# Attention score units on alternating strip pairs, and the router behind the first expert's gate product

## The edit

Unit jj of a group (0 to 3) took strips 2(jj // 2) and the next, with key index jj % 2: units 0 and 1 on strips 0 and 1, units 2 and 3 on strips 2 and 3. Now it takes strips 2(jj % 2) and the next, with key index jj // 2, so that consecutive units use strips 0, 1 and 2, 3 in turn; the place of each head in `probs` follows. And `route` 0 leaves its place behind `xt` 0 and becomes the first entry of `rest`, so that it comes behind the first `gate`, and the side work after it one place later (17 units of it instead of 16 among 16 products).

```diff
-    plan += ... + st("clamp", 16, 17, 18, 19) + st("xt", 0) + st("route", 0)
-    rest = [st("values", 4) + st("clamp", 20, 21) + st("values_copy", 4) + st("route_rank", 0), st("clamp", 22, 23) + st("route_weigh", 0)]
+    plan += ... + st("clamp", 16, 17, 18, 19) + st("xt", 0)
+    rest = [st("route", 0), st("values", 4) + st("clamp", 20, 21) + st("values_copy", 4) + st("route_rank", 0), st("clamp", 22, 23) + st("route_weigh", 0)]
...
         def score_probs(u):
             g, jj = u // 4, u % 4
             heads = probs[:, g % 2, :, :].rearrange("p (r a) t -> p a r t", a=2)
-            return heads[:, jj % 2, 2 * (jj // 2):2 * (jj // 2) + 2, :]
+            return heads[:, jj // 2, 2 * (jj % 2):2 * (jj % 2) + 2, :]
...
-                        strip = slice(32 * (2 * (jj // 2) + q), 32 * (2 * (jj // 2) + q) + 32)
+                        strip = slice(32 * (2 * (jj % 2) + q), 32 * (2 * (jj % 2) + q) + 32)
                         m = pe.matmul(bank[:, bk + q, S * kc:S * kc + S],
-                                      krows[strip, jj % 2, c, S * b + P * kc:S * b + P * kc + P],
+                                      krows[strip, jj // 2, c, S * b + P * kc:S * b + P * kc + P],
                                       qrows[strip, c, S * b:S * b + S], start=True, stop=True)
```

More of the change, by code:

```diff
@@ L155, in step_order @@
     plan += st("delta_mid", 0) + st("delta_out", 0) + st("score", 18, 19) + st("ln_in", 2) + st("score", 20, 21) + st("ln_root", 2)
-    plan += st("ln_out", 2) + st("score", 22, 23) + st("clamp", 16, 17, 18, 19) + st("xt", 0) + st("route", 0)
-    rest = [st("values", 4) + st("clamp", 20, 21) + st("values_copy", 4) + st("route_rank", 0), st("clamp", 22, 23) + st("route_weigh", 0)]
+    plan += st("ln_out", 2) + st("score", 22, 23) + st("clamp", 16, 17, 18, 19) + st("xt", 0)
+    rest = [st("route", 0), st("values", 4) + st("clamp", 20, 21) + st("values_copy", 4) + st("route_rank", 0), st("clamp", 22, 23) + st("route_weigh", 0)]
     def expert(k, mx=None):
```

## The program it belongs to

```python
scores = jnp.einsum('bhsd,bhtd->bhst', q, k) / scale      # clipped, masked, softmax over t
probs = softmax(clip(scores))
ctx = jnp.einsum('bhst,bhtd->bhsd', probs, v)
x = x + gate * layernorm(rs * (ctx @ Wo.T + bo))
# experts, on the layer-normed x
gate_probas = softmax(h @ gate_w + gate_b)                # 7 routed experts, the top 3 are kept
out = expert(h, Ws1, Wsg, Ws2)                            # the shared expert, silu(h@W1) * (h@Wg) @ W2
out += sum(w_e * expert(h, W1[e], Wg[e], W2[e]) for e in range(7))
```

## The kernel as it stood

| | |
|---|---|
| median of 2 runs | 459.08 us (455.93 and 462.23) |
| profiled execution, its own time | 457.91 us |
| span of the profile | 456.1 us |
| TensorE (PE) busy | 382.1 us, 84% |
| VectorE (DVE) busy | 337.8 us, 74% |
| ScalarE (ACT) busy | 156.3 us, 34% |
| score products (line 821) | 36.7 us busy, 256 records |
| mean granted TensorE clock | 0.914 |

### Profiler output for the unedited kernel

One profiled execution on the slowest core, in us unless ns is written; L12 is line 12 of the kernel. 1 busy time (PEld: TensorE's weight loads), 2 busy tenths in 40 slices (PEclk: granted clock), 3 DMA queues, 4 the chain that ended last, 5 costly groups with the idle time before them and its releaser, 6 DMA issues. The chain is left out here.

```text
span 456.1 us, 6630 instructions
## 1 busy us (share of the span) xinstructions
PE 382.1 (84%) x2284; PEld 242.0 (53%) x2288; DVE 337.8 (74%) x841; ACT 156.3 (34%) x235; POOL 139.1 (31%) x160
## 2 busy tenths in 40 slices
PE   7899879999999998999977999999854389850665
PEld 3476447745556645666545677765532156530333
DVE  4488328478545999768999768588895955699895
ACT  3466524423322111331353334341126244340331
POOL 4009900018600631525362643133112130011330
PEclk9999999589999998999998999999988579985776
DMA  8820000003302032322888930890001960000001
GB/s 278 244 69 1 7 4 2 1 0 116 110 29 70 0 93 92 93 92 94 190 213 133 179 94 2 114 171 17 1 0 36 152 66 3 2 1 12 24 13 46
DMA packets 33713, 32.67 MB, mean 72 GB/s; under 512 B 3876, under 2 KB 32784, under 8 KB 33680
## 3 DMA queue, kind: packets, MB, share of 16 engines
q1 hardware_dynamic: 31088, 28.99, 28.0%
q0 software_dynamic: 992, 1.68, 1.2%
q10 hardware_dynamic: 1600, 1.57, 1.1%
HBM read 28.04 MB, written 4.19 MB: 71 GB/s over the span
## 5 line engine op out<-in xcount | busy, mean ns | idle before, releaser
L909 PE MATMUL bank<-xnT,wexp 128*128 128x512 f32 x192 | 90.2, 608 | 0.0
L935 PE MATMUL bank<-wexp,wT 128*128 128x256 f32 x192 | 51.6, 393 | 5.2 <-DVE x L1526 5.2
L909 PEld LDWEIGHTS bank<-xnT,wexp 128*128 128x128 f32 x192 | 36.1, 194 | 36.2 <-issue 33.3
L1198 ACT ACTIVATE silu_sb<-bank 128x512 f32<-128x512 f32 x32 | 19.1, 597 | 86.9 <-PE bank L909 86.8
L1393 DVE TENSOR_SCALAR probs<-probs,hi 128x512 f32<-128x512 f32 x64 | 33.8, 580 | 15.9 <-ACT probs L1148 15.7
L935 PEld LDWEIGHTS bank<-wexp,wT 128*128 128x128 f32 x192 | 35.6, 194 | 15.7 <-issue 11.5
L604 POOL TENSOR_TENSOR mx_grid<-parts,bl 128x1024 bf16<-128x1024 fp8e4 x9 | 17.2, 1908 | 86.8 <-DVE parts L1725 86.8
L1148 ACT ACTIVATE probs<-bank 128x1024 f32<-128x1024 f32 x32 | 32.3, 1026 | 32.2 <-PE bank L821 32.2
L589 POOL TENSOR_TENSOR mxraw<-mxraw,mx_grid 128x512 f32<-128x512 f32 x12 | 15.3, 1271 | 79.9 <-DVE mx_grid L1560 79.9
L821 PE MATMUL bank<-qrep,krep 32*128 32x256 f32 x256 | 36.7, 424 | 1.8 <-issue 1.0
L1076 PE MATMUL bank<-ctx,wexp 128*128 128x512 bf16 x60 | 20.7, 489 | 18.4 <-DVE wexp L1734 8.3
(11 more groups left out here) (274 smaller groups left out, 801.6 us busy)
## 6 DMA issues: line engine op xcount, KB each, us to landing
wexp<-in_L_ffn_W SPq DMA_DIRECT2D x28, 256.0 KB, 4.1
krep<-part_dram SPq DMA_DIRECT2D x32, 128.0 KB, 5.6
qrep<-part_dram SPq DMA_DIRECT2D x32, 128.0 KB, 4.8
wexp<-in_L_ffn_Wg SPq DMA_DIRECT2D x14, 256.0 KB, 4.2
part_dram<-parts POOLq DMA_DIRECT2D x4, 384.0 KB, 3.0
part_dram<-parts SPq DMA_DIRECT2D x4, 384.0 KB, 4.4
x<-in_x ACTq DMA_DIRECT2D x2, 512.0 KB, 7.3
ctx<-in_ctx SPq DMA_DIRECT2D x2, 512.0 KB, 7.1
```

Source lines behind the costliest of these rows:

```text
L909: mm = pe.matmul(bank[:, bk, :], lhs, rhs, start=(kk == 0 and q == 0), stop=(kk == KC - 1 and q == len(terms) - 1))
L935: mm = pe.matmul(bank[:, 2 + pair, D * t:D * t + D], hid[k % 2][m][:, col:col + P], wexp[:, k % WR, 2, m, :], start=(m == 0), stop=(m == 1))
L1198: act.activation(silu_sb[:, w % 2, :], bank[:, 0, :], ACT.Silu if direct else ACT.Tanh, scale=1.0 if direct else 0.5).then_inc(s["sigmoid_ ...
```

## On the chip

Slower: a run takes 1.7% more time than it did.

The changed kernel took 470.22 us (median of 11 runs, 462.36 to 477.68) against 457.91 us before (10 runs, 455.4 to 462.23). Six of the 11 runs, those of 470.2 us and more, had a lower mean granted clock (0.882 to 0.898) and are left out of the ratio; the other five took 462.4 to 469.1 us. The ratio is 1.0169 with a 95% interval of 1.0101 to 1.0237: slower, by about 8 us, and whether by more than 2% these runs leave open. The profiled execution took 464.44 us with a span of 462.7 us, 6.6 us over the span before.

What follows compares the result with a forecast made beforehand. The prediction took TensorE to bound the stretch from 20 to 40 us, busy for all 20.00 us. From 458.0 us it took 1.2 for the scores and 1.4 for the router, giving 455.4 us; range 451.5 to 460.0.

Steps and rivals of the forecast that it cites:

- two neighbouring units on different strips could give at most 0.4 us, 2.8 us for seven such pairs: Score units: second unit's first two products run beside the first's last two, about 0.4 us per pair, 2.8 at most.
- 1.2 us of it would arrive: Score units: of at most 2.8 us, 1.2 us kept, as VectorE is nearly full and exponentials gate the banks.
- the last four score units in a row would gain nothing: Later row of four score units, 7.05 us: no gain, as each waits for the bank of the unit two before.
- the first gate product would start 3.4 us sooner with the router out of its way: Expert stage: the gate product waits for the same evacuated transposes as the router, so starts about 3.4 us sooner.
- the clock would then be back sooner, or else at its old moment, and the router run in 1.8 us: Router's 16 products, 3.58 us at 1.2 GHz: earlier clock saves 1.8 us, old moment nothing; 1.4 us taken.
- moving the attention work one place later costs TensorE nothing, as the experts fill it: Side work among the expert products: shifted one place later, it was counted as costing TensorE nothing.
- The rival, faster scores that idle TensorE and bring the clock down: Between 40 and 75 us: 15 us at half clock add about 7 us, 465 us; no chance of its own given.

## Afterwards

### Why the change made it slower, and where the prediction failed

The forecast was 455.4 us, in a range of 451.5 to 460.0, and it missed on the slow side: the changed kernel took 470.2 us, and 466.3 when it was run again.

The main cause: putting the router's products as a new first entry into the list of side work moved all the side work behind it one place on, and with it VectorE's clamps and ranking from a time in which VectorE had to wait anyway to the stretch ahead of the silu product that the third gate product needs. TensorE waits 3.7 us for it in one trace of the changed kernel and 5.5 us in another, the clock falls to 0.50 (1.2 GHz) at that wait, and 3.4 to 4.4 us of work behind it run at that level. With the router's move alone the kernel took 467.2 us against 459.0; with the alternating strips alone 459.0; with both, but the router put into the same place of the side work as the values product so that nothing moves on, 461.5, and that wait was gone. With two of VectorE's clamps put ahead of the transposes and TensorE's order left as changed, the wait was 0.3 us. Some of the wait is clamps that ran beside GpSimd instructions: the last four ahead of that silu took 3.3 us in the first trace of the changed kernel and 1.7 us in the kernel with two clamps put ahead, where they were done before GpSimd began.

The stretch from the first expert transposes to the output product that waits for VectorE's x (at 172.99 us before) can be added up from the traces, in us: the 88.4 of before, plus the wait for the silu, plus half of what the time at 0.50 outside of waits has over that of before, plus, in the four kernels with the moved order (the last four rows), 0.8 us for two small waits (0.27 and 0.52 us) that come with it.

| kernel | wait | time at 0.50 | worked out | stretch measured |
|---|---|---|---|---|
| before | 0 | 10.3 | | 88.4 |
| strips alone | 0 | 11.4 | 89.0 | 89.0 |
| both, router behind up product | 2.1 | 7.5 | 89.2 | 89.3 |
| both, side work not moved on | 0 | 14.9 | 90.8 | 90.6 |
| both, clamps ahead | 0.3 | 14.6 | 91.7 | 91.9 |
| router's move alone | 5.5 | 9.8 | 94.4 | 94.8 |
| changed kernel again | 5.5 | 11.1 | 95.1 | 95.4 |
| changed kernel | 3.7 | 17.9 | 96.7 | 97.0 |

So of 8.5 us lost in this stretch of the first trace of the changed kernel, 3.7 are the wait, 1.7 the clock's second fall, 2.1 its later first return, 0.8 the small waits; 1.1 us gained ahead of the stretch come off, and 0.8 us behind it, which leaves the 6.6 us between the two spans. The wait and the second fall stand in every trace with the moved order in which VectorE's clamps were left in their place; the late return does not, and it differs between two executions of one program. The table explains this stretch only: behind it the eight traces took 281.4 to 287.2 us, and the longer ones had more time at 0.50 there (55 us in the shortest, 72 us in the longest).

Point by point:

- **That two neighbouring units on different strips could give at most 0.4 us, 2.8 us for seven such pairs: mis-sized.** Five pairs went from 2.00 to 1.16 us, twice that, as the second unit ran almost wholly beside the first; with two more (1.36 and 1.49 us) the seven gave 5.4 us. The Trainium skill says under "Key Properties" of "TensorEngine Tiling (Array Packing)" that different tiles can load weights and multiply in parallel; by that rule, the trace agrees, 1.16 us for four strips against 1.13 for two.
- **That 1.2 us of it would arrive, as VectorE is nearly full and the exponentials gate the banks: right in direction, near in size by luck.** 1.1 us reached the expert stage in the first trace, but of a gain of some 6 us, over twice the 2.8 allowed: new and longer waits took the rest, 1.85 us for VectorE's clamps, 1.47 for VectorE's normalised rows, 0.84 more for a ScalarE copy and 0.83 more for an exponential. In the time it came to nothing (ratio 1.0006 with the strips alone). The Trainium skill says under "PSUM Bottleneck" of "TensorEngine Tiling (Array Packing)" that tiling speeds up TensorE and not the evacuation of PSUM behind it. The waits for the exponential, the copy and the normalised rows, which all read PSUM, agree; the largest one, for the clamps, is for work in SBUF.
- **That the last four score units in a row would gain nothing: wrong by 0.7 us.** They went from 7.05 to 6.38 us.
- **That the first gate product would start 3.4 us sooner with the router out of its way: right.** It started at 86.18 us instead of 90.66, 3.4 us for the router and 1.1 us for the scores.
- **That the clock would then be back sooner, or else at its old moment, and the router run in 1.8 us: half wrong.** With the router's move alone it did so (1.85 us); in the changed kernel's first trace the clock was back 11.8 us after the gate product's start, 3.1 us later than before, and the router took 3.42 us. That the clock could come back later than at its old moment was no case of the prediction.
- **That moving the attention work one place later costs TensorE nothing, as the experts fill it: the step that failed.** This term stood at nothing, and it measured 3.7 and 5.5 us of waiting in the two traces of the changed kernel, with the second fall of the clock on top (1.7 and 2.2 us). It looked at TensorE's queue alone. VectorE and ScalarE follow the same plan in order, and what they had in that place moved with it. The trace before showed how little room there was: the silu that the third gate product needs was done at 106.23 us, 0.15 us ahead of that product.
- **The rival, faster scores that idle TensorE and bring the clock down: seen, but small.** With the strips alone it fell for about 3.4 us at 28.4 us, and in the repeated run of the changed kernel at 51.1 us, each at the end of one of the waits that the faster scores brought or made longer; that is 1.7 us each, not 7, and part of why the gain did not arrive.

Open is what the router between gate and up products costs without the moved work: the kernels with nothing moved on took 461.5 and 462.2 us with the router behind the first gate product and behind the first up product, against 459.0 and 460.7 for the kernel before on the same chips, and the traces do not show one clock moment that would explain both. Open too is how much of the loss is the clock by chance. At the same mean clock the changed kernel was still slower: at 0.915 and 0.918 it took 464.1 and 462.4 us, the kernel before at 0.914 to 0.918 took 456.7 to 457.9. So some 5 to 6 us do not hang on the mean clock.

### What to carry to other kernels

Where all engines follow one plan, a step moved for one engine moves for all: ask of each engine what its own part of the moved step waits for, and which work now stands between that wait and the next product another engine needs. Inserting one unit into a woven list shifts the whole list; here the same step put inside an existing unit took 461.5 us, where the shifted list took 467.2 us with the old strips on the same chip, and 466.3 with both changes on another. Time taken from one engine's products counts only up to the next wait for another engine.

### What the runs showed of the hardware

Two score units of two 32-row strips each, on four different strips, took 1.16 us, hardly more than one takes alone (1.13), against 2.00 us on the same two strips. The clock's return is not fixed by the program: with TensorE busy without a gap from the first gate product on, it stayed at 0.50 for another 11.8 us in one execution of the changed kernel and for 4.0 us in the other; over all eight traces it came 3.1 to 12.2 us after the first gate product's start. Of an earlier return only a part came back as time here, since the same VectorE work then made the wait longer (5.5 us instead of 3.7): the third gate product started 22.0 us after the first in the one execution and 20.0 us after it in the other.

VectorE's clamps (128x512, float32) took at most 0.49 us each when no GpSimd instruction ran beside them, and up to 1.39 us beside one. So what was moved cost more in its new place than in its old one: two units' clamps took 2.1 us in the kernel before, and 3.3 and 3.8 us in the two executions of the changed kernel.
